# Row tables in pieces during the projections, and joined output halves in the attention

## The chip, the cores and the metric

The kernel runs on one core of a Trainium2 chip. The metric is the device time of one execution in microseconds, as the median over runs. The core has TensorE (PE; its weight loads are PEld), VectorE (DVE), ScalarE (ACT), GpSimd (POOL) and SyncE (SP), which issues all DMAs of this kernel on one queue; 16 DMA engines carry them out.

## What is computed

An attention block with relative position bias and a residual, on x of shape 2 x 64 x 48 x 512 (two images, 3072 positions, 8 heads of 64 channels), all in float32:

```python
x_flat = _gn(x).reshape(b, s, d)
qkv = x_flat @ w_qkv
q, k, v = ...
attn = jnp.einsum('bhqd,bhkd->bhqk', q, k) * scale
bias = rel_row_tab[rel_row] + rel_col_tab[rel_col]
attn = softmax(attn + bias)
out = jnp.einsum('bhqk,bhkd->bhqd', attn, v) @ w_out
x + out
```

The bias of a query and a key is one entry of a row table plus one of a column table. Group normalisation has 32 groups of 16 channels per image.

## The kernel before

It has three stages. Float32 products are made of fp32r halves: a value is rounded (hi), the remainder is kept (lo), and hi x hi, hi x lo and lo x hi are added up in PSUM.

**Projections.** x is normalised and multiplied with w_qkv in 12 tiles of 512 positions (`over_tiles`, L258: some tiles stand in a hardware loop). A tile has 12 steps of 12 matmuls (L577): eight for Q and K, four for V. For Q and K, ScalarE writes the rounded part from PSUM (L748), VectorE the remainder (L996), into four rotating stages, and SyncE stores them to DRAM scratch (L316); V takes one copy (L752) and a store (L323). At the head of a tile VectorE and ScalarE normalise and split x for the next tile. GpSimd waits for the whole stage to end (`projection_over`).

**Attention.** 8 heads x 12 groups (6 per image) of 512 queries, 96 groups in all. `over_heads` writes out head 0 and head 7 and loops three times over a pair of heads. A group has six batches k of two key pairs s; keys are in three column blocks. In a batch TensorE makes, in this order, one max unit (L595), the scores of two pairs (L629 to L640), a second max unit, and the products with V of the two pairs before (L659); at batch 3 it adds the key sums of the previous group (L670). A max unit is a rough score tile of 128 queries, two halves in two PSUM banks; VectorE adds the bias to it and keeps the maximum (L1048), 14 units ahead of use (`LEAD`), and TensorE fills the same banks again only after that. SyncE writes the maxima into q_rows by small DMAs (L374). ScalarE takes the exponential (L780) into eight rotating buffers pT, GpSimd adds them up over the key pairs (L886, 11 adds a group), and TensorE multiplies them with V.

The bias enters the scores by a further matmul (L640) against `rows`: five tables per head, one per distance of column blocks, 63 partitions x 1792, which hold row and column entries in rounded and remainder form. Tables 0 to 2 of head 0 are made ahead of the attention by GpSimd (sums, L861), ScalarE (rounding, L766) and VectorE (remainder, L1031), between the first max units. All others are made during the attention, in four parts each: VectorE sums (L1019), ScalarE rounds (L766), VectorE subtracts (L1031). `ROW_BUILDS` fixes the batches: (8, 3), (10, 3) and (11, 2) for the next head, (0, 3) and (2, 3) for the head itself. Their inputs are three small loads per head (`load_row_tables`). A bfloat16 bias for the maxima is made in columns by ScalarE (L784) in the groups from 1 on.

A product with V has two halves, one for each of two key tiles, on PSUM partitions 0 to 63 and 64 to 127 of one bank. At the end of a group ScalarE copies both (`stage_o`, L792) and SyncE stores both (`store_o`, L381). The products of the next group wait for that copy.

**Output.** 12 tiles of 512 positions. SyncE loads both halves (`load_o`, L422), the inverse sums, broadcast (L429), and x (L435); GpSimd adds the halves (L919), VectorE multiplies (L1108), ScalarE rounds (L843), VectorE takes the remainder (L1110), TensorE does 48 matmuls (L718), VectorE adds x (L1119), SyncE stores (L531). Two buffers rotate. The loads of tile n + 2 are issued after the add of tile n, and after the store of tile n - 1.

Of the kernel before, what the change touches and what calls it, by code (L numbers as in the profile page):

```python
# [16 lines left out]
CB = 16  # L17
# [51 lines left out]
ROW_BUILDS = {(8, 3): (0, 1), (10, 3): (1, 1), (11, 2): (2, 1), (0, 3): (3, 0), (2, 3): (4, 0)}  # L69
LOW_PARTS = 4  # L70
FIRST_ROWS = 3
# [5 lines left out]
ROWS_USED = {0: (8, 0), 1: (10, 0), 2: (11, 4), 3: (0, 0), 4: (0, 0)}  # L77
# [5 lines left out]
def batch_after(gg, k, n):  # L83
    return divmod(gg * NK + k + n, NK)
# [19 lines left out]
def attention_kernel(nc, xT, w_qkv, w_out, row_win, col_win, row_rows, col_rows, col_less, neg_lo,  # L104
                     onehots, avg_in, outT):
    with ExitStack() as ctx:  # L106
# [10 lines left out]
        o_dram = nc.dram_tensor("o_scratch", [NIT, 2, D, S + 16], F32).ap()  # L117
        sum_dram = nc.dram_tensor("sum_scratch", [B, HEADS, S], F32).ap()
        inv_dram = nc.dram_tensor("inv_scratch", [B, HEADS, S], F32).ap()

        with ExitStack() as one:
# [7 lines left out]
            small = sb("small", [128, 336], F32, one)  # L129
            avg = small[:, 0:128]  # L130
# [4 lines left out]
        with ExitStack() as two:  # L135
            bias = sb("bias", [128, 2, ND, UR * CB], BF16, two)
            rows = sb("rows", [128, ND, WR * CB], F32R, two)
            rows_sum = sb("rows_sum", [128, WR * CB], F32, two)
# [10 lines left out]
            o_stage = sb("o_stage", [128, GQ], F32, two)  # L149
# [4 lines left out]
            rrow_t = sb("rrow_t", [128, WR], F32, two)  # L154
            rcol_t = sb("rcol_t", [128, ND, CB], F32, two)
            rless_t = sb("rless_t", [128, ND, CB], F32, two)
            neg_lo_t = sb("neg_lo_t", [128, 1], F32, two)
# [5 lines left out]
        n_rows = WR * CB  # L163
        p_flat = pT.rearrange("p a h n -> p (a h n)")
        sums_of = [rows_sum[:], p_flat[:, 0:n_rows], p_flat[:, 2 * 2 * GQ:2 * 2 * GQ + n_rows]]
        with ExitStack() as three:
            wo_sb = sb("wo_sb", [128, CT, C], F32, three)
            o_in = [sb("o_in0", [128, CT, 2, TT], F32, three)]
            inv_bc = [sb("inv_bc0", [128, CT, TT], F32, three)]
            o_in.append(sb("o_in1", [128, CT, 2, TT], F32, three))  # L170
# [37 lines left out]
        rows_in = sem("rows_in")  # L208
# [49 lines left out]
        def over_tiles(eng, tile, between=None):  # L258

            for b in range(B):  # L260
                def pair(i, ends):
                    for par in range(2):
                        t = 2 * i + par
                        tile(b * NTT + t, b, t, par,
                             (b, t + 1) if not (ends and par) else (b + 1, 0) if b + 1 < B else None)
                if b == 0:

                    tile(0, 0, 0, 0, (0, 1))
                    if between:
                        between()  # L270
                    tile(1, 0, 1, 1, (0, 2))
                with eng.Fori(1 if b == 0 else 0, NTT // 2 - 1) as i:
                    pair(i, False)
                pair(NTT // 2 - 1, True)
# [14 lines left out]
        def projection_over(eng):  # L289

            eng.wait_ge(proj_done, PROJ0 + NM * B * NTT)
            for s in range(4):
                eng.wait_ge(qk_stored[s], QKST0 + 32 * 2 * B * NTT)
                eng.wait_ge(v_stored[s], VST0 + 16 * B * NTT)

# [3 lines left out]
        def _(sp):  # L299
# [10 lines left out]

            def store(n, b, t, par, following):
                for m in range(8):
                    sp.wait_ge(lo_done, LO0 + 8 * n + m + 1)
                    dram = q_dram if m < 4 else k_dram
                    for hh in range(2):
# [4 lines left out]
                        ).then_inc(qk_stored[m % 4], 16)  # L320
                for s in range(4):
# [6 lines left out]
            over_tiles(sp, store)  # L328
# [37 lines left out]
            def load_row_tables(h):  # L366
                sp.dma_start(rrow_t[:], row_rows[h]).then_inc(rows_in, 16)
                sp.dma_start(rcol_t[:], col_rows[h]).then_inc(rows_in, 16)
                sp.dma_start(rless_t[:], col_less[h]).then_inc(rows_in, 16)
# [813 lines left out]
```

## Time and profile before

| | us |
|---|---|
| median of 3 runs | 3543.27 |
| lowest, highest | 3535.6, 3545.55 |
| profiled execution, its own time | 3536.98 |
| span of that execution | 3535.2 |
| projections end (last V evacuation) | about 445 |
| first scores | 498.9 |
| attention ends (last key sums) | about 3298 |

The page gives each engine's busy time as a share of the span. Such a share is a mean over three unlike stages, and a busy PE counts matmuls that overlap. So the stages are read one by one: by busy time in a stretch, by what ended a wait, and by the times at which the same event comes back.

### The profile page before, as it was taken

To read this page: it belongs to the slowest core of one execution; us is meant where nothing else is said; L and a number is where in the kernel's file an instruction comes from. 1 tells how busy PE (TensorE), PEld (TensorE's weight loads), DVE (VectorE), ACT (ScalarE), POOL (GpSimd) and SP (SyncE) were. 2 spreads that over 40 slices of the span, in tenths; PEclk is the share of its full clock that TensorE was granted. 3 is DMA by queue.
4 is the path that set the end of the run, shared out by engine and by line. 5 is a ranking of instruction groups with operands and counts; after the bars stand their busy time and mean duration, and the time that the engine had idled before them with its cause. 6 is when DMAs were issued, how large, how long until landed. Compare 5 with 4: busy or idle time off the path is not lost. (4 is left out here: it accounts for less than half of the span.)

```text
span 3535.2 us, 64306 instructions
## 1 busy us (share of the span) xinstructions
PE 3219.5 (91%) x22280; PEld 2003.1 (57%) x22280; DVE 2198.2 (62%) x3316; ACT 1756.1 (50%) x2123; POOL 2654.6 (75%) x1082
## 2 busy tenths in 40 slices
PE   4999949999999999989999999899999999999567
PEld 3888825555555555555555555555555555555455
DVE  6332267568656865786578657865786578654233
ACT  2222226754774477447744774477457744444110
POOL 0000058999998899989988998899989988999422
PEclk9999969999999999999999999999999999999788
DMA  6655621211121112011202120212020202021898
GB/s 226 176 155 158 172 62 32 57 35 49 33 61 27 51 33 61 24 53 33 61 24 56 28 61 24 57 28 61 24 61 24 62 23 59 24 56 33 197 285 236
DMA packets 276319, 263.27 MB, mean 74 GB/s; under 512 B 174480, under 2 KB 175504, under 8 KB 274960
## 3 DMA queue, kind: packets, MB, share of 16 engines
q1 hardware_dynamic: 275984, 258.99, 26.8%
q8 instruction: 188, 3.08, 0.4%
q14 instruction: 147, 1.20, 0.1%
HBM read 157.65 MB, written 101.06 MB: 73 GB/s over the span
## 5 line engine op out<-in xcount | busy, mean ns | idle before, releaser
L886 POOL TENSOR_TENSOR acc_p<-acc_p,pT 128x1024 f32<-128x1024 f32 x864 | 2104.3, 2436 | 182.5 <-ACT pT L780 107.8
L1048 DVE CUSTOM_DVE_ANT_0 junk<-ps,bias 128x1024 bf16<-128x1024 f32 x1152 | 1410.6, 1225 | 835.1 <-PE ps L595 823.9
L780 ACT ACTIVATE pT<-ps 128x1024 f32<-128x1024 f32 x1152 | 1117.4, 1022 | 1024.7 <-PE ps L640 1014.9
L659 PE MATMUL ps<-pT,v_sb 128*64 128x512 f32 x4608 | 1116.6, 605 | 0.0
L640 PE MATMUL ps<-q_rows,rows 63*128 63x256 f32 x4608 | 920.4, 280 | 0.0
L631 PE MATMUL ps<-q_hi,k_st 64*128 64x512 f32 x2304 | 914.4, 397 | 0.0
L629 PE MATMUL ps<-q_hi,k_st 64*128 64x512 f32 x2304 | 911.5, 396 | 0.1
L633 PE MATMUL ps<-q_rows,k_st 64*128 64x512 f32 x2304 | 901.3, 391 | 0.0
L640 PEld LDWEIGHTS ps<-q_rows,rows 63*128 63x128 f32 x4608 | 868.0, 188 | 23.0
L595 PE MATMUL ps<-k_max,q_hi 64*128 64x512 f32 x2304 | 549.9, 462 | 175.7 <-DVE maxes L1048 155.0
L595 PEld LDWEIGHTS ps<-k_max,q_hi 64*128 64x128 f32 x2304 | 280.1, 185 | 626.3 <-DVE maxes L1048 559.2
L659 PEld LDWEIGHTS ps<-pT,v_sb 128*64 128x64 f32 x4608 | 279.7, 136 | 471.9 <-issue 354.1
L629 PEld LDWEIGHTS ps<-q_hi,k_st 64*128 64x128 f32 x2304 | 428.4, 186 | 68.4 <-ACT pT L780 4.1
L633 PEld LDWEIGHTS ps<-q_rows,k_st 64*128 64x128 f32 x2304 | 428.8, 186 | 23.2
L631 PEld LDWEIGHTS ps<-q_hi,k_st 64*128 64x128 f32 x2304 | 430.7, 187 | 0.0
L784 ACT ACTIVATE bias<-row_t,col_t 128x120 bf16<-128x120 f32 x560 | 376.3, 921 | 0.4
L848 POOL MEMSET ones<- 128x32 f32 x1 | 0.1, 125 | 447.8 <-DMA v_scratch<-v_stage 447.8
L886 POOL TENSOR_TENSOR acc_p<-pT 128x1024 f32<-128x1024 f32 x96 | 229.4, 2390 | 52.8 <-ACT pT L780 46.9
L886 POOL TENSOR_TENSOR acc<-acc_p,pT 128x1024 f32<-128x1024 f32 x96 | 237.6, 2475 | 8.8
L1031 DVE SCALAR_TENSOR_TENSOR rows<-rows,neg_lo_t,rows_sum 64x448 fp32r<-64x448 f32 x152 | 237.8, 1565 | 7.7 <-ACT rows L766 2.4
L1019 DVE TENSOR_TENSOR rows_sum<-rrow_t,rcol_t 64x448 f32<-64x448 f32 x148 | 216.8, 1465 | 5.3
L919 POOL TENSOR_TENSOR o_raw<-o_in 128x2048 f32<-128x2048 f32 x12 | 55.0, 4580 | 157.4 <-DMA o_in<-o_scratch 156.1
(71 smaller groups left out, 2231.3 us busy)
## 6 DMA issues: line engine op xcount, KB each, us to landing
q_scratch<-qk_stage SPq DMA_DIRECT2D x96, 256.0 KB, 3.8
k_scratch<-qk_stage SPq DMA_DIRECT2D x96, 256.0 KB, 3.2
q_hi<-q_scratch SPq DMA_DIRECT2D x192, 128.0 KB, 2.8
k_st<-k_scratch SPq DMA_DIRECT2D x48, 512.0 KB, 3.9
o_scratch<-o_stage SPq DMA_DIRECT2D x96, 256.0 KB, 2.1
o_in<-o_scratch SPq DMA_DIRECT2D x96, 256.0 KB, 12.6
x_sb<-in_xT SPq DMA_DIRECT2D x8, 1536.0 KB, 10.4
v_scratch<-v_stage SPq DMA_DIRECT2D x48, 256.0 KB, 2.6
```

The costliest lines, as they stand in the source:

```text
L595: mm = nc.tensor.matmul(banks[:, half, :], q_hi[at, gl % 3, t * 128:(t + 1) * 128], k_max[at, gl // NG % B, c, :], start=True, stop=True)
L629: nc.tensor.matmul(ps[:, up, :], k_hi, q_hi[0:D, q_at, :], start=i < 2, stop=False, skip_group_check=True)
L631: nc.tensor.matmul(ps[:, low, :], k_lo, q_hi[D:128, q_at, :], start=i < 2, stop=False, skip_group_check=True)
L633: mm = nc.tensor.matmul(ps[:, up, :], k_hi, q_rows[0:D, par, :], start=False, stop=i >= 2, skip_group_check=True)
L640: mm = nc.tensor.matmul(ps[:, low, qb * n:(qb + 1) * n], rows[D:KB, c_low - g // 2 + NCB - 1, row * CB:row * CB + 128], q_rows[D:KB, par, ...
L659: mm = nc.tensor.matmul(ps_o[half * D:(half + 1) * D, :], v_sb[:, j, :], pT[:, pair_buffer(at, s), half, :], start=(s == 0), stop=(s == NP ...
L780: nc.scalar.activation(pT[:, pair_buffer(gg, s)], ps[:, bank:bank + 2, :], ACT.Exp).then_inc(exp_done, 1)
L784: nc.scalar.activation(bias[:, odd, d, :].rearrange("p (u j) -> p u j", j=CB)[:, :, j], row_t[:], ACT.Identity, bias=col_t[:, d, j:j + 1]) ...
L886: nc.gpsimd.tensor_tensor(dst[:], src, pT[:, pair_buffer(gg, s)], ALU.add).then_inc(pool_added, 1)
L1019: nc.vector.tensor_tensor(rows_sum[D:128].rearrange("p (u j) -> p u j", j=CB)[:, at], rrow_t[D:128, at].unsqueeze(2).to_broadcast([D, us, ...
L1031: nc.vector.scalar_tensor_tensor(out=r, in0=r.bitcast(F32), scalar=neg_lo_t[D:128], in1=sums[D:128, at], op0=ALU.mult, op1=ALU.add).then_i ...
L1048: nc.vector.tensor_tensor_reduce(out=junk[:, c, :], in0=banks.rearrange("p a n -> p (a n)"), in1=bias[:, (odd + gl // HG) % 2, cb - c + NC ...
```

## The change

Projections: GpSimd makes all 40 row tables there, two tables at a time on 128 partitions and in four pieces per pair (80 pieces of 128 x 448), with one sum buffer. ScalarE rounds a piece behind the evacuation of a step of Q or K (`round_piece`), VectorE writes the remainder behind its own (`low_piece`), SyncE stores it to DRAM scratch (`store_piece`) behind that step's stores; this goes on in tiles 1 to 10, a piece in each of eight steps. GpSimd starts a sum only when the remainder of the piece before is written. The tile loop is written out in full. Attention: finished tables are loaded from DRAM (`load_rows`) in place of the builds, the first five behind K and V at the start. ScalarE copies only the upper half of a group's outputs, VectorE adds the lower half from PSUM (`join_o`) behind the first max unit of batch 1, one joined half is stored, and the products of the next group wait for the join. Output: one half is loaded, GpSimd's add is gone, and the loads of tile n + 2 wait for the multiply of tile n.

```diff
+            def store_piece(q):
+                p, part = divmod(q, ROW_PARTS)
+                sp.wait_ge(rows_ready, q + 1)
+                sp.dma_start(
+                    rows_dram[2 * p:2 * p + 2].rearrange("t r n -> (t r) n")[
+                        :, part * UP * CB:(part + 1) * UP * CB],
+                    pieces[:, q % 2].bitcast(F32)).then_inc(rows_stored[q % 2], 16)
+                if part == ROW_PARTS - 1 and p + 2 < ROW_PAIRS:
+                    load_pair(p + 2)
...
+            def load_rows(h, n):
+                sp.dma_start(rows[D:128, ROW_ORDER[n], :].bitcast(F32), rows_dram[h * ND + n]).then_inc(rows_in[n], 16)
...
             for c in BLOCKS[0]:
                 load_k(0, 0, c)
+                load_rows(0, ROW_ORDER.index(c + NCB - 1))
             for c in BLOCKS[0]:
                 load_v(0, 0, c)
+            for n in range(NCB, ND):
+                load_rows(0, n)
...
+                    if gg == 8 and not last:
+                        load_rows(h + 1, 0)
+                    if gg == 10 and not last:
+                        load_rows(h + 1, 1)
+                    if gg == 0 and not first:
+                        load_rows(h, 3)
+                        load_rows(h, 4)
...
+                        if b == 1:
+                            load_rows(nh, 2)
...
                 if s == 0:
-                    wait(pe, o_staged, G)
+                    wait(pe, o_joined, G)
...
+            def round_piece(q):
+                act.wait_ge(rows_summed, q + 1)
+                wait(act, rows_stored[q % 2], 16 * (q // 2))
+                nc.scalar.activation(pieces[:, q % 2], piece_sum[:], ACT.Copy).then_inc(rows_rounded, 1)
...
-                wait(act, o_stored, 16 * G)
-                nc.scalar.activation(o_stage[:], ps_o, ACT.Copy).then_inc(o_staged, 1)
+                wait(act, o_joined, G)
+                nc.scalar.activation(o_stage[:], ps_o[D:128], ACT.Copy).then_inc(o_staged, 1)
...
+                wait(pool, rows_ready, q)
+                nc.gpsimd.tensor_tensor(
+                    piece_sum.rearrange("p (u j) -> p u j", j=CB),
+                    row[:, part * UP:(part + 1) * UP].unsqueeze(2).to_broadcast([128, UP, CB]),
+                    col.unsqueeze(1).to_broadcast([128, UP, CB]), ALU.add).then_inc(rows_summed, 1)
...
+            def low_piece(q):
+                dve.wait_ge(rows_rounded, q + 1)
+                r = pieces[:, q % 2]
+                V.scalar_tensor_tensor(out=r, in0=r.bitcast(F32), scalar=neg_lo_t[:], in1=piece_sum[:],
+                                       op0=ALU.mult, op1=ALU.add).then_inc(rows_ready, 1)
...
+            def join_o(h, gg):
+                G = HG * h + gg
+                dve.wait_ge(o_staged, G + 1)
+                wait(dve, o_stored, 16 * G)
+                nc.vector.tensor_tensor(o_sum[:], ps_o[0:D], o_stage[:], ALU.add).then_inc(o_joined, 1)
...
+                            if (k, i) == (1, 0) and not (first and gg == 0):
+                                join_o(h, gg - 1)
...
-                sp.dma_start(o_dram[it, :, :, g * GQ:(g + 1) * GQ].rearrange("l d n -> (l d) n"), o_stage[:]
+                sp.dma_start(o_dram[it, :, g * GQ:(g + 1) * GQ], o_sum[:]
...
-                nc.gpsimd.tensor_tensor(o_raw[:, par], o_in[par][:, :, 0, :], o_in[par][:, :, 1, :], ALU.add
-                                        ).then_inc(o_joined, 1)
...
-                nc.vector.tensor_tensor(o_raw[:, par], o_raw[:, par], inv_bc[par][:], ALU.mult).then_inc(o_scaled, 1)
+                nc.vector.tensor_tensor(o_raw[:, par], o_in[par][:], inv_bc[par][:], ALU.mult).then_inc(o_scaled, 1)
```

## Rows read from the trace of the kernel before

**Rows 1.** Page, busy time of the engines with their shares of the span.
```profile
PE 3219.5 (91%) x22280; PEld 2003.1 (57%) x22280; DVE 2198.2 (62%) x3316; ACT 1756.1 (50%) x2123; POOL 2654.6 (75%) x1082
```
**Rows 2.** Windows, projections: stretch, length, busy us (instructions) by engine, PEclk, DMA, GB/s.
```profile
125.00:165.00 40.00, 40.00 (x178) 33.14 (x177) 11.88 (x17) 10.39 (x16) 0.00 (x0) 1.00 0.64 169
```
**Rows 3.** Timeline, ScalarE, one projection step: start, length, instruction, idle before and releaser.
```profile
167.50 0.60 ACT L748 ACTIVATE qk_stage<-ps 128x512 fp32r<-128x512 f32 x1 [2.12 <-PE ps L577]
```
**Rows 4.** Timeline, SyncE: output stores of groups 0, 15, 19 and 93 (of 96).
```profile
537.59 0.35 SPq L381 DMA_DIRECT2D o_scratch<-o_stage  x1
...
971.85 0.36 SPq L381 DMA_DIRECT2D o_scratch<-o_stage  x1
...
1080.23 0.37 SPq L381 DMA_DIRECT2D o_scratch<-o_stage  x1
...
3237.79 0.34 SPq L381 DMA_DIRECT2D o_scratch<-o_stage  x1
```
**Rows 5.** Waits over the span: who <- for whom, us in total, times, longest.
```profile
PE ps L595 <- DVE maxes L1048: 155.0, 247, 8.4
...
ACT qk_stage L748 <- DMA q_scratch<-qk_stage: 16.9, 4, 12.8
```
**Rows 6.** Chain that ended last, output phase: start, length, what.
```profile
3393.12 4.60 POOL o_raw L919
...
3411.97 4.59 POOL o_raw L919
...
3515.82 13.99 PE ps L718 x48
```
**Rows 7.** Windows, output phase, columns as in rows 2.
```profile
3400.00:3500.00 100.00, 68.76 (x247) 54.35 (x248) 39.64 (x36) 11.45 (x6) 22.99 (x5) 0.84 1.06 284
```
**Rows 8.** Single lines of VectorE: ns min/median/max of an instruction, first and last start.
```profile
L1019 DVE TENSOR_TENSOR rows_sum<-rrow_t,rcol_t x148: 622/1412/2672, 512.5 to 3030.7; 64x448 f32<-64x448 f32 x148
...
L1031 DVE SCALAR_TENSOR_TENSOR rows<-rows,neg_lo_t,rows_sum x152: 1129/1428/3865, 468.5 to 3046.6; 64x448 fp32r<-64x448 f32 x152
...
L1048 DVE CUSTOM_DVE_ANT_0 junk<-ps,bias x1152: 1162/1225/1227, 461.3 to 3253.7; 128x1024 bf16<-128x1024 f32 x192
```
**Rows 9.** Timeline, GpSimd in a group without a build.
```profile
1028.23 22.10 POOL L886 TENSOR_TENSOR acc_p<-acc_p,pT 128x1024 f32<-128x1024 f32 x9
```
**Rows 10.** Waits in 1521 to 1556 us, at the back edge of the loop.
```profile
PEld ps L595 <- issue: 3.7, 2, 3.5
```
**Rows 11.** Lines by form: instructions, busy us, mean ns of one, idle before.
```profile
L1119 DVE TENSOR_TENSOR y_out<-ps,x_in 128x512 f32<-128x512 f32 x48 | 30.1, 683 | 9.9 <-PE ps L718 9.9
...
L861 POOL TENSOR_TENSOR pT<-rrow_t,rcol_t 64x1792 f32<-64x1792 f32 x2 | 6.7, 3330 | 0.3
L1031 DVE SCALAR_TENSOR_TENSOR rows<-rows,neg_lo_t,pT 64x448 fp32r<-64x448 f32 x8 | 5.1, 684 | 0.1
```
**Rows 12.** Timeline, batches 0 and 1 of a group without a build.
```profile
1025.26 0.60 ACT L792 ACTIVATE o_stage<-ps 128x512 f32<-128x512 f32 x1 [0.71 <-PE ps L659]
...
1025.71 1.23 DVE L1048 CUSTOM_DVE_ANT_0 junk<-ps,bias 128x1024 bf16<-128x1024 f32 x1 [1.07 <-PE ps L595]
...
1027.61 0.20 PEld L659 LDWEIGHTS ps<-pT,v_sb 128*64 128x64 f32 x4 [0.25 <-issue]
...
1027.83 1.23 DVE L1048 CUSTOM_DVE_ANT_0 junk<-ps,bias 128x1024 bf16<-128x1024 f32 x1 [0.88 <-PE ps L595]
```
**Rows 13.** Timeline between projections and attention.
```profile
458.67 8.10 SPq L346 DMA_DIRECT2D v_sb<-v_scratch  x3
...
460.32 1.65 PE L595 MATMUL ps<-k_max,q_hi 64*128 64x512 f32 x6 [15.42 <-DMA k_max<-k_scratch]
...
498.89 0.31 PEld L629 LDWEIGHTS ps<-q_hi,k_st 64*128 64x128 f32 x1
```
**Rows 14.** Page, DMA issues: count, KB each, median us from issue to landing.
```profile
k_st<-k_scratch SPq DMA_DIRECT2D x48, 512.0 KB, 3.9
...
k_max<-k_scratch SPq DMA_DIRECT2D x32, 384.0 KB, 5.1
```

More of the change, by code:

```diff
@@ L80, with row_piece @@
 ADDS = NP - 1
-def batch_after(gg, k, n):
-    return divmod(gg * NK + k + n, NK)
+def row_piece(n, m):
+    if n in ROW_TILES and m < 8:
+        yield (n - ROW_TILES[0]) * 8 + m
 def bias_columns(gg, k):
@@ L129, in attention_kernel @@
             small = sb("small", [128, 336], F32, one)
+            pair_t = sb("pair_t", [128, 2, WR + 2 * CB], F32, one)
+            piece_sum = sb("piece_sum", [128, UP * CB], F32, one)
+            pieces = sb("pieces", [128, 2, UP * CB], F32R, one)
+            neg_lo_t = sb("neg_lo_t", [128, 1], F32, one)
             avg = small[:, 0:128]
@@ L207, in attention_kernel @@
         bias_in = sem("bias_in")
-        rows_in = sem("rows_in")
+        pair_in = [sem(f"pair_in{k}") for k in range(2)]
+        neg_lo_in = sem("neg_lo_in")
+        rows_stored = [sem(f"rows_stored{k}") for k in range(2)]
+        rows_in = [sem(f"rows_in{n}") for n in range(ND)]
         bias_ready = sem("bias_ready")
@@ L256, in wait, with over_tiles @@
                 eng.wait_ge(s, value)
[L258 to L274, printed above, removed]
+        def over_tiles(tile, between=None):
+            for n in range(B * NTT):
+                b, t = divmod(n, NTT)
+                tile(n, b, t, n % 2, divmod(n + 1, NTT) if n + 1 < B * NTT else None)
+                if n == 0 and between:
+                    between()
         def over_heads(eng, head):
@@ L294, in projection_over @@
                 eng.wait_ge(v_stored[s], VST0 + 16 * B * NTT)
+            for par in range(2):
+                eng.wait_ge(rows_stored[par], 16 * ROW_PAIRS * ROW_PARTS // 2)
         block = ctx.enter_context(nc.Block())
@@ L320, in store @@
                         ).then_inc(qk_stored[m % 4], 16)
+                    for q in row_piece(n, m):
+                        store_piece(q)
                 for s in range(4):
@@ L468, in head @@
                         load_bias_tables(h + 1)
-                    if gg == 5 and not last:
-                        sp.wait_ge(rows_summed, LOW_PARTS * ND * (h + 1))
-                        load_row_tables(h + 1)
+                    if gg == 8 and not last:
[5 more added lines that the diff above has]
+                        load_rows(h, 4)
                     if last and gg == HG - 1:
@@ L821, in head @@
                                 bias_column(1 - odd, d, j)
-                        for at, (n, ahead) in ROW_BUILDS.items():
-                            if batch_after(*at, 1) == (gg, k) and not (ahead and last):
-                                used, more = ROWS_USED[n]
-                                wait(act, pair_filled, NP * (HG * h + used) + more)
-                                round_rows(ND * (h + ahead) + n, ROW_ORDER[n])
             over_heads(act, head)
@@ L846, in _ @@
         def _(pool):
+            for q in range(ROW_PAIRS * ROW_PARTS):
+                p, part = divmod(q, ROW_PARTS)
+                row, col, less = (pair_t[:, p % 2, i:j] for i, j in ((0, WR), (WR, WR + CB), (WR + CB, WR + 2 * CB)))
+                if part == 0:
+                    pool.wait_ge(pair_in[p % 2], 48 * (p // 2 + 1))
+                    nc.gpsimd.tensor_tensor(col, col, less, ALU.subtract).then_inc(cols_less, 1)
+                    pool.wait_ge(cols_less, p + 1)
+                wait(pool, rows_ready, q)
[3 more added lines that the diff above has]
+                    col.unsqueeze(1).to_broadcast([128, UP, CB]), ALU.add).then_inc(rows_summed, 1)
             projection_over(pool)
@@ L1065, in _ @@
                 max_unit(0, 0, w // NU, w % NU, ps[:, 2 * (w % 3):2 * (w % 3) + 2, :], early=True)
-                if w >= NCB and w < NCB + FIRST_ROWS * LOW_PARTS // 2:
-                    for part in range(2):
-                        n, p = divmod(2 * (w - NCB) + part, LOW_PARTS)
-                        low_rows(n, ROW_ORDER[n], p)
             dve.wait_ge(onehots_set, 1)
@@ L1120, in add_x @@
                                             ALU.add).then_inc(out_added, 1)
+            dve.wait_ge(sums_ready, NGROUPS)
+            for par in range(2):
+                dve.wait_ge(max_row_in[par], 16 * GT * NGROUPS // 2)
+            dve.wait_ge(pair_used, NP * NGROUPS)
             low_o(0)
```

155 lines of the change are left out of this document (46 added, 109 removed).

## The prediction

> **What bounds the kernel now.** I read the page's engine shares first: TensorE is busy 91% of the span and GpSimd 75% [rows 1], so three stages have to be told apart. In the projections (tiles 1 to 11, to about 445 us) TensorE fills the whole stretch while VectorE and ScalarE are under a third busy and GpSimd does nothing [rows 2]; one step there takes 0.60 + 2.12 = 2.72 us, at whose end ScalarE waits for TensorE [rows 3]. In the attention I took the store of each group's outputs (L381) as a clock. Between the stores of group 0 and group 93 lie 93 intervals, 3237.79 - 537.59 = 2700.2 us, or 29.03 us each; but the four from group 15 to 19, in the middle of a head, take (1080.23 - 971.85)/4 = 27.095 us [rows 4]. I went through all intervals: the long ones (28.1 to 34.7 us) are the eight of each head in which VectorE builds row tables, the other four are always 27.1, although bias columns are made and K and V reloaded in them. The wait that ends last in the long ones is TensorE's for the maxima of VectorE, 155 us by itself [rows 5]. In the output phase the chain alternates between a GpSimd add and 14 us without a releaser, 18.85 us a tile (3411.97 - 3393.12) [rows 6]; there the DMA engines are busy throughout and move 284 GB/s [rows 7]. So: TensorE, then TensorE disturbed by VectorE, then DMA.
>
> **Attention: the builds leave.** 152 rounding remainders and 148 sums of VectorE (L1031, L1019; 1.4 us each at the median) [rows 8], their 38 ScalarE copies and the three table loads per head leave. If every interval falls to 27.095 us, 93 of them take 2519.8 us: 180.4 us less. What can be late next? GpSimd: nine adds take 22.10 us without a gap [rows 9], 2.456 us each, eleven a group make 27.0 us. That is only 0.1 below TensorE's 27.1, so no interval gets shorter than the clean ones, but none is held up either. One kind of stall isn't VectorE's: at the loop's back edge (heads 2 and 4) TensorE's queue waits 3.5 us for nothing that the profile shows [rows 10]. Two such stay: 7 us kept. Group 0, ahead of the first store, has one build; I count its gain at nothing (bound 4 us).
>
> **Attention: the join.** Per group ScalarE's copy keeps its length (it halves the partitions, not the columns), and VectorE gains one add of 64x512 with one operand in PSUM, one in SBUF. The nearest row is the output add of that form, 683 ns [rows 11]; 96 of them are 66 us of VectorE, which has the room. But products of pair 0 now wait for it. In a clean group the copy starts at 1025.26 and takes 0.60, VectorE's maximum of that step runs 1025.71 to 1026.94, the products' weights load at 1027.61 and the next maximum starts at 1027.83 [rows 12]. The join goes behind the first maximum: 1026.94 + 0.05 + 0.68 = 1027.67, and about 0.08 more to TensorE, 1027.75: 0.15 us after the products would start, and just ahead of the next maximum, so nothing queued behind it on VectorE is late. 0.15 x 95 = 14 us. It can't gain, as products never start earlier. Its upper bound depends on whether GpSimd, which is running all the time, holds the join: VectorE's adds with both operands in SBUF took 622 to 2672 ns, the maxima with one operand in PSUM 1162 to 1227 in all 1152 cases [rows 8]. The join is of the second kind, so I take 0.15, up to 0.3 (29 us); the first kind is a rival. On SyncE the store of outputs now waits some 1.7 us longer; behind it stand a V load and the second maximum's DMA, which need it later than that.
>
> **Projections: the pieces.** 80 pieces of 128x448, eight in each of tiles 1 to 10. Each costs a GpSimd sum (3.33 us for 1792 columns, a quarter is 0.83), a ScalarE copy (under the 0.60 of 512 columns) and a VectorE remainder (684 ns where GpSimd is idle, as it is here, since it waits for that remainder) [rows 3, 11]. In a chain with about 0.2 for semaphores: 0.83 + 0.60 + 0.68 + 0.2 = 2.3 us, under the step of 2.72. ScalarE then has 1.2 and VectorE 1.4 us of work in 2.72; VectorE starts each tile late, after normalising the next, and catches up. Behind the waiting round stands the next evacuation; four V steps without a piece and eight PSUM banks take up what slips. On SyncE each piece adds a store, each pair three small loads, to two stores a step. DMA is at 64% there [rows 2]; 80 x 0.23 MB = 18.4 MB at 284 GB/s is 65 us, some 20 points more. I count nothing; the cover gone, the nearest row is the 16.9 us that evacuations now wait for stores [rows 5]. A gain is excluded, as TensorE is busy in all 40 of 40 us. The removed loop of tiles is worth nothing for the same reason.
>
> **Between the stages.** The first maxima run at 460.3, the first scores at 498.9 [rows 13], 38.6 us for 14 maxima because remainders stand between them. Without these, 14 x 1.225 [rows 8] and four small reductions, some 1.2 with their waits, end at 479.5. But instead of 56 to 40 KB of inputs, five finished tables (2.29 MB) are queued on the same DMA queue behind K, two of them behind V, and all ahead of the DMAs of the first maxima (SyncE is in order). Today the last V load is issued at 466.8 (458.67 + 8.10) [rows 13]; at 284 GB/s the tables take 8 us more, but they go to 64 partitions only, and such loads are slower: 384 KB of k_max land after 5.1 us, 512 KB of k_st on all partitions after 3.9 [rows 14], a ratio of 1.8 per byte, so 8 to 14.5 us. The queue is empty at 475 to 481, and a landing of some 3 us follows: the scores can start at 479.5 to 484. I take 482: 17 us gained, with bounds of 10 and 20.
>
> The Trainium skill, "SBUF — State Buffer", Door 1: The DMA port swizzle, says that partitions 64 to 127 reach only 8 of the 16 DMA ports, 196 GB/s in its measurement of a 64-partition transfer, against 328 for all partitions. By that the tables take an estimated 11.7 us instead of 8.1 and the sum moves by some 3 us; the trace agrees in kind (5.1 against 3.9 us). Inside the attention the other 35 tables are loaded one to two groups ahead of their use or further, so there nothing waits.
>
> **Output phase.** Per tile the DMAs move 2.10 (both halves) + 1.05 + 1.05 + 1.05 = 5.24 MB, at 284 GB/s 18.5 us, as read; with one half 4.19 MB, 14.8 us. Eleven tiles are loaded after the attention: 11 x 3.7 = 41 us less. For that the chain has to fit: multiply, copy, remainder and add follow one another in about 9 us; TensorE took 13.99 us for 48 matmuls in the last tile [rows 6], close below 14.8. GpSimd's 4.6 us add leaves the chain too, but the multiply also waits for the inverses, which land about as much later: bounds 30 and 46.
>
> **Sum.** The profiled execution took 3536.98 us (span 3535.2). 3537 - 17 - (180 - 7 - 14) - 41 = 3320. The median of the three timed runs is 6 us above it, within their spread. Least: 3537 - 20 - 4 - 180 - 46 = 3287. Most: 3537 - 10 - (180 - 10 - 29) - 30 = 3356, with the 6 us 3362.
>
> **Rivals.** (a) The join is held by GpSimd: it takes L1019's median of 1412 ns, 0.73 us more, 95 times: 3320 + 70 = 3390. For it: GpSimd runs without a gap [rows 9]; against it: the maxima. (b) Slower than before: the same mechanism at its dearest, the join waiting out a whole GpSimd add in every group. The gain without the join is 231 us, so it decides from 2.4 us a group; L1031 reached 3865 ns [rows 8], which would hold the products 3.3 us: 3320 - 14 + 95 x 3.3 = 3620. (c) The output phase keeps its period, because TensorE at 14 us a tile and the order on SyncE, not bytes, take over: 3361. For it: the 13.99. Against: DMA is full. (d) The pieces do hold up evacuations: 80 ScalarE rounds of 0.55 us land on the path, 44 us: 3364. (e) The long intervals aren't due to VectorE but to something else in those groups, and stay: 3320 + 159 = 3479. Against it stands that the last head, which builds two tables instead of five, is long only in the groups around these two builds.
>
> **How the numbers follow.** Forecast 0.64, (a) 0.10, (b) 0.03, (c) 0.10, (d) 0.08, (e) 0.05. The range of 3285 to 3364 holds the forecast's own bounds and (c) and (d), 0.82. About 0.3% (11 us) is what a measurement tells from no change: faster in all cases but (b), 0.96; within 0.01, where small parts of several meet; slower 0.03.
>
> **What would show it.** Intervals of 27.1 to 27.3 us between output stores in all groups but the two at the back edge; joins of 0.68 us; first scores at about 482; projections ending at 445; output tiles 15 us apart with DMA still full. Wrong: joins over 1 us, TensorE idle in the projections, scores waiting for the first maxima's DMA beyond 484, tiles at 18 us.

## The result, and the profile after

The changed kernel takes 3308.7 us (median of 4 runs, 3303.71 to 3312.57) against 3543.69 us of the kernel before, run beside it on the same chip: a ratio of 0.934, 95% interval 0.9319 to 0.9361. The forecast was 3320. The profiled execution took 3311.51 us, its span is 3309.7; the span before was 3535.2, so 225.5 us are gone. This is where they went, by the same five marks in both traces:

| stretch | before us | after us | gained | forecast |
|---|---|---|---|---|
| start to first scores | 498.89 | 482.98 | 15.9 | 17 |
| first scores to store of group 0 | 38.70 | 34.65 | 4.0 | 0 |
| 93 intervals between stores of groups 0 and 93 | 2700.20 | 2524.72 | 175.5 | 159 |
| store of group 93 to first output multiply | 67.41 | 74.21 | -6.8 | 0 |
| first output multiply to the end | 230.0 | 193.1 | 36.9 | 41 |

**Engines and stages.** First the page's line of busy times, the counterpart of [rows 1].
```profile
PE 3155.9 (95%) x22280; PEld 1976.7 (60%) x22280; DVE 1830.9 (55%) x3177; ACT 1724.3 (52%) x2163; POOL 2614.5 (79%) x1166
```
VectorE lost 367 us of work; TensorE has the same 22280 instructions, and its share rose to 95%. Then the windows of a stretch of the projections and of one of the output phase, to be laid beside [rows 2] and [rows 7] (stretch, length, busy us and instructions of PE, PEld, DVE, ACT, POOL; PEclk, DMA, GB/s).
```profile
125.00:165.00 40.00, 40.00 (x179) 33.10 (x178) 18.39 (x28) 14.62 (x25) 10.33 (x13) 1.00 0.84 223
3180.00:3280.00 100.00, 76.47 (x294) 60.68 (x295) 46.55 (x41) 12.98 (x7) 0.00 (x0) 0.90 1.06 269
```
In the projections TensorE is still busy for all of the 40 us although VectorE has 6.5 us more work in them, ScalarE 4.2 and GpSimd 10.3, and DMA went from 0.64 to 0.84. In the output phase the DMA engines are as full as before, but move 269 GB/s instead of 284.

**The price of the new operations**, lines by form (instructions, busy us, mean ns of one, idle before and releaser):
```profile
L871 POOL TENSOR_TENSOR piece_sum<-pair_t 128x448 f32<-128x448 f32 x80 | 76.1, 951 | 277.8 <-DVE pieces L1007 277.8
...
L1048 DVE TENSOR_TENSOR o_sum<-ps,o_stage 64x512 f32<-64x512 f32 x96 | 65.1, 678 | 32.6 <-ACT o_stage L817 32.6
...
L1007 DVE SCALAR_TENSOR_TENSOR pieces<-pieces,neg_lo_t,piece_sum 128x448 fp32r<-128x448 f32 x80 | 54.7, 683 | 134.3 <-ACT pieces L767 134.3
L767 ACT ACTIVATE pieces<-piece_sum 128x448 fp32r<-128x448 f32 x80 | 46.2, 577 | 161.7 <-DMA rows_scratch<-pieces 126.2 <-POOL piece_sum L871 35.4
```
The join takes 678 ns, the piece 0.95 + 0.58 + 0.68 us. New is what the last line ends with: ScalarE waits 126 us for stores of earlier pieces (there are two piece buffers). An evacuation stands behind each such round, and TensorE doesn't notice.

**Between the stages**, the timeline of SyncE and TensorE, to be laid beside [rows 13].
```profile
458.38 14.32 SPq L364 DMA_DIRECT2D v_sb<-v_scratch  x3
472.74 1.81 SPq L386 DMA_DIRECT2D rows<-rows_scratch  x2
474.66 2.47 SPq L391 DMA_DIRECT2D q_rows<-neg_max  x4
...
482.98 0.76 PE L652 MATMUL ps<-q_hi,k_st 64*128 64x512 f32 x1 [4.09 <-DMA q_rows<-neg_max]
```
SyncE is busy for 14.32 us with the first head's V loads instead of 8.10, with three tables queued ahead of them, between the K loads; then come two more tables, and only then the maxima's DMAs, which TensorE waits for.

**Attention**, SyncE's stores of outputs, as in [rows 4]: group 0, the two groups around each back edge, and group 93.
```profile
517.63 0.51 SPq L398 DMA_DIRECT2D o_scratch<-o_sum  x1
...
1439.12 0.55 SPq L398 DMA_DIRECT2D o_scratch<-o_sum  x1
...
1468.93 0.55 SPq L398 DMA_DIRECT2D o_scratch<-o_sum  x1
...
2092.23 0.55 SPq L398 DMA_DIRECT2D o_scratch<-o_sum  x1
...
2121.14 0.56 SPq L398 DMA_DIRECT2D o_scratch<-o_sum  x1
...
3042.35 0.53 SPq L398 DMA_DIRECT2D o_scratch<-o_sum  x1
```
All long intervals are gone: nearly every one of the 93 is 27.06 to 27.14 us (a few reach 27.28), apart from the back edges with 1468.93 - 1439.12 = 29.81 and 28.91. The mean is (3042.35 - 517.63)/93 = 27.15.

**The join in its place**, timeline of VectorE and TensorE's weight loads around batch 1, as in [rows 12].
```profile
1274.57 1.23 DVE L1031 CUSTOM_DVE_ANT_0 junk<-ps,bias 128x1024 bf16<-128x1024 f32 x1 [1.07 <-PE ps L618]
1275.72 0.08 DVE L1031 DVE_READ_ACCUMULATOR2_ANT maxes<- 128x1 f32 x1
1275.72 0.68 DVE L1048 TENSOR_TENSOR o_sum<-ps,o_stage 64x512 f32<-64x512 f32 x1
...
1276.47 0.20 PEld L682 LDWEIGHTS ps<-pT,v_sb 128*64 128x64 f32 x4 [0.25 <-DVE o_sum L1048]
...
1276.68 1.23 DVE L1031 CUSTOM_DVE_ANT_0 junk<-ps,bias 128x1024 bf16<-128x1024 f32 x1 [0.29 <-PE ps L618]
```
The products' weights load 1276.47 - 1274.57 = 1.90 us after the maximum starts. Before it was 1027.61 - 1025.71 = 1.90 too [rows 12]. The join starts when the maximum's accumulator read starts, not when it ends, and that is enough to cost nothing.

**The end of the attention**, GpSimd's timeline: a group in the loop, a group of head 7, and its last additions; then VectorE's first and last output multiply.
```profile
2425.06 22.07 POOL L900 TENSOR_TENSOR acc_p<-acc_p,pT 128x1024 f32<-128x1024 f32 x9
...
2777.39 22.57 POOL L900 TENSOR_TENSOR acc_p<-acc_p,pT 128x1024 f32<-128x1024 f32 x9
...
3085.55 19.76 POOL L900 TENSOR_TENSOR acc_p<-acc_p,pT 128x1024 f32<-128x1024 f32 x8 [0.43 <-POOL acc_p L900]
3105.45 2.34 POOL L900 TENSOR_TENSOR acc<-acc_p,pT 128x1024 f32<-128x1024 f32 x1
...
3116.56 2.28 DVE L1082 TENSOR_TENSOR o_raw<-o_in,inv_bc 128x2048 f32<-128x2048 f32 x1
...
3286.50 2.29 DVE L1082 TENSOR_TENSOR o_raw<-o_in,inv_bc 128x2048 f32<-128x2048 f32 x1 [6.51 <-DMA inv_bc<-inv_scratch]
```
The last store of outputs is issued at 3091.86, but GpSimd's last addition ends at 3107.79; the key sums, the inverses and the first multiply have to wait for it. From the last store to the first multiply it is 24.70 us, before it was 3305.20 - 3285.92 = 19.28. Eleven multiplies later stands the last: (3286.50 - 3116.56)/11 = 15.45 us a tile, before (3509.16 - 3305.20)/11 = 18.54.

### The profile page after: what moved, and what is told of

Same layout as the page of the kernel before. It is cut to its first block and busy times, and to the rows that moved or that the text cites. A ratio compares the mean times of both kernels' runs of the same rounds, so it can differ in the third digit from the quotient of the medians.

```text
span 3309.7 us, 64209 instructions
## 1 busy us (share of the span) xinstructions
PE 3155.9 (95%) x22280; PEld 1976.7 (60%) x22280; DVE 1830.9 (55%) x3177; ACT 1724.3 (52%) x2163; POOL 2614.5 (79%) x1166
## 5 line engine op out<-in xcount | busy, mean ns | idle before, releaser
L900 POOL TENSOR_TENSOR acc_p<-acc_p,pT 128x1024 f32<-128x1024 f32 x864 | 2058.6, 2383 | 84.5 <-POOL acc_p L900 3.4
L618 PEld LDWEIGHTS ps<-k_max,q_hi 64*128 64x128 f32 x2304 | 295.4, 185 | 448.8 <-DVE maxes L1031 376.4
L618 PE MATMUL ps<-k_max,q_hi 64*128 64x512 f32 x2304 | 531.9, 449 | 27.7 <-DMA k_max<-k_scratch 13.4
L656 PEld LDWEIGHTS ps<-q_rows,k_st 64*128 64x128 f32 x2304 | 425.1, 185 | 24.7
L871 POOL TENSOR_TENSOR piece_sum<-pair_t 128x448 f32<-128x448 f32 x80 | 76.1, 951 | 277.8 <-DVE pieces L1007 277.8
L900 POOL TENSOR_TENSOR acc<-acc_p,pT 128x1024 f32<-128x1024 f32 x96 | 228.9, 2384 | 8.8
L600 PE MATMUL ps<-x_hi,w_hi 128*128 128x512 f32 x384 | 150.9, 393 | 8.2 <-DVE x_lo L983 7.9
L600 PE MATMUL ps<-x_lo,w_hi 128*128 128x512 f32 x384 | 150.5, 392 | 0.0
L600 PE MATMUL ps<-x_hi,w_lo 128*128 128x512 f32 x384 | 150.4, 392 | 0.0
```

The lines of the kernel that those rows point to most:

```text
L600: mm = nc.tensor.matmul(bank, lhs, rhs, start=(k == 0), stop=(k == len(steps) - 1))
L618: mm = nc.tensor.matmul(banks[:, half, :], q_hi[at, gl % 3, t * 128:(t + 1) * 128], k_max[at, gl // NG % B, c, :], start=True, stop=True)
L656: mm = nc.tensor.matmul(ps[:, up, :], k_hi, q_rows[0:D, par, :], start=False, stop=i >= 2, skip_group_check=True)
L871: nc.gpsimd.tensor_tensor(piece_sum.rearrange("p (u j) -> p u j", j=CB), row[:, part * UP:(part + 1) * UP].unsqueeze(2).to_broadcast([128, ...
L900: nc.gpsimd.tensor_tensor(dst[:], src, pT[:, pair_buffer(gg, s)], ALU.add).then_inc(pool_added, 1)
```

## The experiments

The first theory was the forecast's: builds off VectorE are the gain in the attention, one loaded half is the gain in the output phase, and the join is nearly free because its operand is in PSUM. The rivals were that the join or GpSimd takes over the pace, and that the pieces are hidden only by luck. Times are set against 3311.5, the profiled execution of the changed kernel, where a run has a single time.

**One part alone: the tables without the join.** `rows_only` keeps the pieces and takes back the join, with its copy, its store and GpSimd's addition in the output phase:
```diff
-                nc.scalar.activation(o_stage[:], ps_o[D:128], ACT.Copy).then_inc(o_staged, 1)
+                nc.scalar.activation(o_stage[:], ps_o, ACT.Copy).then_inc(o_staged, 1)
...
-                            if (k, i) == (1, 0) and not (first and gg == 0):
-                                join_o(h, gg - 1)
...
+                nc.gpsimd.tensor_tensor(o_raw[:, par], o_in[par][:, :, 0, :], o_in[par][:, :, 1, :], ALU.add
+                                        ).then_inc(o_joined, 1)
```


> The row tables are made in pieces during the projections, but the outputs take their old way: both halves copied, stored, loaded, and added by GpSimd in the output phase. If the builds are what made the intervals between output stores long, they are 27.09 us here too (93 of them 2525 us), and only the output phase goes back: tiles 18.8 us apart, some 37 us more than the changed kernel, 3346 us. If the join had a part in the shorter attention (by its half-size stores, say), the intervals are longer than 27.1 us and the time is above 3360 us.

Measured: 3357.85 us (median of 4), ratio to before 0.9486, 95% 0.9464 to 0.9508. The intervals are 27.09 to 27.10 us in most groups, as with the join, and all 93 take 2525.6 us against 2524.7, so the join neither costs nor gains anything in the attention. Between the profiled executions of this and the changed kernel lie 3352.6 - 3309.7 = 42.9 us, of which the last store of outputs has only 2.0 (3093.85 against 3091.86). The rest is the output phase, whose chain alternates again as in [rows 6]:
```profile
3167.99 4.60 POOL o_raw L929
...
3225.90 4.60 POOL o_raw L929
```
(chain of `rows_only`: start, length, what.) A tile takes some 19.3 us there, (3225.90 - 3167.99)/3; over all eleven it is 18.95.

**The other part alone: the join without the tables.** `join_only` is the kernel before with `join_o`, the half copy, the half store and the half load, and its row builds left in place:
```diff
-                wait(act, o_stored, 16 * G)
-                nc.scalar.activation(o_stage[:], ps_o, ACT.Copy).then_inc(o_staged, 1)
+                wait(act, o_joined, G)
+                nc.scalar.activation(o_stage[:], ps_o[D:128], ACT.Copy).then_inc(o_staged, 1)
...
+                            if (k, i) == (1, 0) and not (first and gg == 0):
+                                join_o(h, gg - 1)
```


> Only the join is taken over; the row tables are built during the attention as before. If the two parts add up, the attention keeps its 2700 us for 93 intervals, the output phase shortens by some 37 us, and the time is 3507 us. A rival: where VectorE is already late (a group with a build), the join stands behind sums and remainders, and the products wait for it: up to 1.4 us in each of some 56 groups, up to 80 us, so 3510 to 3590 us and intervals of 32 us and more.

Measured: 3522.1 us (median of 4), ratio 0.9943, 95% 0.9921 to 0.9965. The 93 intervals are 23 us longer than before (3263.74 - 540.43 = 2723.3). The four undisturbed intervals of a head stay at 27.1. Among the others a typical long one goes from 30.6 us to 31.9, while the shorter ones between them fall from 28.2 to 27.1; the 23 us are what is left over all. Here are three stores with long intervals between them, in SyncE's timeline:
```profile
1181.25 0.54 SPq L382 DMA_DIRECT2D o_scratch<-o_sum  x1
...
1213.13 0.55 SPq L382 DMA_DIRECT2D o_scratch<-o_sum  x1
...
1244.98 0.55 SPq L382 DMA_DIRECT2D o_scratch<-o_sum  x1
```
So the same join is free where TensorE sets the pace and is paid for in the stretches in which VectorE does. From the last store to the end the kernel gains 38.5 us (3285.92 to 3535.2 before, 3310.84 to 3521.6 here). Therefore the two parts don't add up: 3544.32 - 3357.85 = 186 and 3544.32 - 3522.1 = 22 make 208 of the 235 us between the medians. The tables make room for the join.

**Who sets 27.09 us?** `half_add` lets GpSimd add one of the eleven pairs only half:
```diff
-                nc.gpsimd.tensor_tensor(dst[:], src, pT[:, pair_buffer(gg, s)], ALU.add).then_inc(pool_added, 1)
+                new = pT[:, pair_buffer(gg, s)]
+                if s == 5:
+                    nc.gpsimd.tensor_tensor(dst[:, 0], src[:, 0], new[:, 0], ALU.add).then_inc(pool_added, 1)
+                else:
+                    nc.gpsimd.tensor_tensor(dst[:], src, new, ALU.add).then_inc(pool_added, 1)
```


> One of GpSimd's eleven adds of a group (pair 5) takes only the first of the two key tiles, so half a pair is left out of the softmax sums. GpSimd then needs about 1.1 us less in a group, 25.9 instead of 27.1. If TensorE sets the pace (six batches of 4.42 and 0.57 for the key sums), intervals stay at 27.09 us and GpSimd gets gaps of about 1 us a group. If GpSimd sets it, intervals fall by up to 1.1 us, to 26.0, and the time by up to 100 us.

Measured: 3290.97 us. The intervals stay at 27.09, and GpSimd now stops about once a group for ScalarE, as this row of its timeline shows:
```profile
1252.05 7.31 POOL L904 TENSOR_TENSOR acc_p<-acc_p,pT 128x1024 f32<-128x1024 f32 x3 [1.01 <-ACT pT L805]
```
GpSimd doesn't set the pace in the loop. But the kernel is still 20 us faster. The last store stands at 3091.28, only 0.6 us earlier; from there to the first multiply (3104.58) it is 13.3 us, not 24.7: GpSimd's backlog at the end of the attention costs these 11.4. The other 8.5 us lie in the output phase, which the edit doesn't touch, and are no more than what runs of the changed kernel differ by (3303.71 to 3312.57).

**Where is the join's edge?** `join_two` makes the addition twice, the first time into a tile that nobody reads:
```diff
+            o_low = sb("o_low", [D, GQ], F32, two)
...
+                nc.vector.tensor_tensor(o_low[:], ps_o[0:D], o_stage[:], ALU.add)
                 nc.vector.tensor_tensor(o_sum[:], ps_o[0:D], o_stage[:], ALU.add).then_inc(o_joined, 1)
```


> The addition on VectorE is made twice per group, the first time into a tile that nobody reads (the result is unchanged). In the changed kernel the join (0.68 us) starts at 1275.72, when the accumulator read of the step before it starts, and ends at 1276.40; the products' first weight load starts at 1276.47, at the same 1.90 us after the step's start as in the kernel before (1025.71 to 1027.61). So the join is either just at the edge of what the products wait for, or the products wait for something else and there is room. Theory A (at the edge: the products are held by the join, and TensorE, which sets the 27.09 us, has no slack to take it up): a second addition of 0.68 us moves the products by about 0.65 us in each of 96 groups, the steps are 27.7 us long, and the whole is about 3311 + 62 = 3373. GpSimd's work per group (11 additions, 27.06 us inside the loop) would then have 0.6 us of slack and lose its backlog at the end, some 8 us back: 3365. Theory B (there is room): the intervals stay at 27.09 and the time at 3311.

Measured: 3359.17 us; 27.67 us between stores in nearly all groups, 0.58 more. Timeline of VectorE, then of TensorE:
```profile
1265.14 0.08 DVE L1032 DVE_READ_ACCUMULATOR2_ANT maxes<- 128x1 f32 x1
1265.14 0.68 DVE L1049 TENSOR_TENSOR o_low<-ps,o_stage 64x512 f32<-64x512 f32 x1
1265.74 0.67 DVE L1050 TENSOR_TENSOR o_sum<-ps,o_stage 64x512 f32<-64x512 f32 x1
1266.34 1.21 DVE L1032 CUSTOM_DVE_ANT_0 junk<-ps,bias 128x1024 bf16<-128x1024 f32 x1
```
```profile
1266.47 1.94 PE L683 MATMUL ps<-pT,v_sb 128*64 128x512 f32 x8 [0.51 <-DVE o_sum L1050]
```
The second addition starts 0.60 us after the first, and 0.58 of that shows in each interval: theory A, with 0.58 in place of 0.65. The join stands exactly at the edge, and what comes on top of it is paid for almost in full. 93 x 0.58 = 54 us, and the last store is 3145.81 - 3091.86 = 54 us later. GpSimd now has time to keep up: from the last store to the first multiply (3160.75) it is 14.9 us, not 24.7. Of the whole 48 us remain (3359.2 - 3311.5).

**Is PSUM what makes the join cheap?** In `sbuf_join` ScalarE copies both halves, so VectorE adds two operands from SBUF:
```diff
-                nc.scalar.activation(o_stage[:], ps_o[D:128], ACT.Copy).then_inc(o_staged, 1)
+                nc.scalar.activation(o_stage[:], ps_o[D:128], ACT.Copy)
+                nc.scalar.activation(o_low[:], ps_o[0:D], ACT.Copy).then_inc(o_staged, 1)
...
-                nc.vector.tensor_tensor(o_sum[:], ps_o[0:D], o_stage[:], ALU.add).then_inc(o_joined, 1)
+                nc.vector.tensor_tensor(o_sum[:], o_low[:], o_stage[:], ALU.add).then_inc(o_joined, 1)
```


> ScalarE copies both halves, into two tiles of the same partitions, and the join adds them from SBUF. If the join is cheap because one operand is in PSUM, and GpSimd holds VectorE where both are in SBUF, the joins here take what the sums of the kernel before took, 0.6 to 2.7 us, 1.4 at the median, the products wait some 0.7 us and more, and intervals are 27.8 us or longer (65 us and more in all). If the operands don't matter, joins take 0.6 to 0.7 us and intervals stay at 27.1 to 27.2 us; the second copy of 0.6 us ends about when the maximum does.

Measured: 3378.57 us, intervals of 27.7 to 28.2. The line of the join alone (ns min/median/max):
```profile
L1050 DVE TENSOR_TENSOR o_sum<-o_low,o_stage x96: 678/1425/2891, 518.0 to 3169.1; 64x512 f32<-64x512 f32 x96
```
The same 64 x 512 addition starts from 678 ns, which is what nearly every join takes in the changed kernel (677 to 683), but has a median of 1425 and reaches 2891, less than a GpSimd addition (2.38) more. One join in VectorE's timeline, and the addition beside it in GpSimd's:
```profile
1276.27 1.64 DVE L1050 TENSOR_TENSOR o_sum<-o_low,o_stage 64x512 f32<-64x512 f32 x1
```
```profile
1274.96 2.40 POOL L902 TENSOR_TENSOR acc_p<-pT 128x1024 f32<-128x1024 f32 x1
```
The join ends at 1277.91, some half a us after GpSimd's addition (1277.36). Rival (a) of the forecast thus had the right price, 1.41 us, but for a join with both operands in SBUF, which the changed kernel doesn't make. The Trainium skill, "SBUF — State Buffer", Who interferes with whom, says that a VectorE instruction with two SBUF inputs contends with a GpSimd instruction that reads SBUF, and one with at most one SBUF input, outside the two-port performance modes, doesn't. The two kernels agree with both halves of that. (ScalarE's second copy is also new in this kernel. In this group it ends at 1275.78, ahead of the join, which starts 1.15 us after its maximum as in the changed kernel; for the whole 67 us the two weren't separated.)

**How far does the cover of the pieces reach?** `dense_pieces` makes two pieces per step in tiles 1 to 5, in place of one in tiles 1 to 10:
```diff
-ROW_TILES = range(1, 11)
+ROW_TILES = range(1, 6)
...
-        yield (n - ROW_TILES[0]) * 8 + m
+        for i in range(2):
+            yield (n - ROW_TILES[0]) * 16 + 2 * m + i
```


> The same 80 pieces, but two in each step, so that they are done in tiles 1 to 5. A piece is a chain over GpSimd, ScalarE and VectorE of some 2.3 us by the prediction, two are longer than the step of 2.72 us, so the cover is gone: eight steps need 8 x 4.6 = 37 us where a tile has 32.6, and some 4 us a tile or 20 us in all come onto TensorE's path; more where the two piece buffers wait for their stores (4.0 us to landing). If the chain has more cover than that, the projections still end at 445 us.

Measured: 3377.85 us, 66 more. Up to the first store of outputs it is 72.6 us more (590.18 instead of 517.63); the attention is as in the changed kernel, with 2.5 us more, nearly all at the back edges, and behind the store of group 93 this execution was 8.8 us shorter. The window that stands above for the changed kernel, and five rounds of ScalarE in it:
```profile
125.00:165.00 40.00, 30.36 (x127) 23.49 (x126) 17.18 (x24) 13.68 (x24) 12.95 (x16) 0.99 0.65 183
```
```profile
147.23 0.58 ACT L768 ACTIVATE pieces<-piece_sum 128x448 fp32r<-128x448 f32 x1 [2.59 <-DMA rows_scratch<-pieces]
...
149.59 0.58 ACT L768 ACTIVATE pieces<-piece_sum 128x448 fp32r<-128x448 f32 x1 [1.78 <-POOL piece_sum L872]
...
152.01 0.58 ACT L768 ACTIVATE pieces<-piece_sum 128x448 fp32r<-128x448 f32 x1 [1.36 <-POOL piece_sum L872]
...
154.37 0.58 ACT L768 ACTIVATE pieces<-piece_sum 128x448 fp32r<-128x448 f32 x1 [1.78 <-POOL piece_sum L872]
...
157.99 0.58 ACT L768 ACTIVATE pieces<-piece_sum 128x448 fp32r<-128x448 f32 x1 [2.55 <-DMA rows_scratch<-pieces]
```
Four pieces take 157.99 - 147.23 = 10.76 us, 2.69 each. Sixteen a tile are 43 us, ten more than the tile's 12 steps of 2.72. Five tiles make 52 of the 72.6 us. The rest wasn't worked out; in the four stretches of 40 us from 165 to 325 us, in which TensorE now has gaps, its mean granted clock was 0.87 to 0.91, where it was 1.00 in the changed kernel. One piece per step, with four steps a tile that have none, is hidden; two aren't.

**The back edges.** `heads_out` writes all heads out:
```diff
-            head(0, 0, True, False)
-            with eng.Fori(0, HEADS // 2 - 1) as i:
-                head(2 * i + 1, 1, False, False)
-                head(2 * i + 2, 0, False, False)
-            head(HEADS - 1, 1, False, True)
+            for h in range(HEADS):
+                head(h, h % 2, h == 0, h == HEADS - 1)
```


> The loop over pairs of heads is written out; nothing else changes. The two long intervals that are left (29.8 and 28.9 us, at the back edges) are then 27.1 like all others, 4.5 us less in all. If they have another cause, they stay; if instructions fetched for the first time cost more than those of a loop, other intervals get longer.

Measured: 3354.22 us, 43 more. The two long intervals are gone, as expected. But after the first 17 groups nearly all others go from 27.09 to between 27.75 and 28.1. The waits of the whole span show who is late:
```profile
ACT pT L802 <- POOL acc_p L897: 234.4, 320, 1.7
...
ACT pT L802 <- POOL acc L897: 118.3, 81, 1.8
```
In the changed kernel ScalarE waits only 20 us for GpSimd's additions. GpSimd's timeline gives the reason:
```profile
2910.34 22.59 POOL L897 TENSOR_TENSOR acc_p<-acc_p,pT 128x1024 f32<-128x1024 f32 x9
```
Nine additions take 22.59 us here, and 22.07 in the loop of the changed kernel. A single one takes 2384 ns at the median in both; what grew is the space between them, (22.07 - 9 x 2.384)/8 = 0.08 us in the loop, (22.59 - 9 x 2.384)/8 = 0.14 in written-out code. Eleven times 0.06 is 0.7 us a group, and 27.06 becomes 27.76. So GpSimd is the pace as soon as its code isn't in a loop. The row at 2777.39 shown above, 22.57 us, is the same thing in head 7 of the changed kernel, which is written out: there GpSimd falls back by 27.76 - 27.09 = 0.67 us a group. Its last addition of a group starts 0.98 us after the output store at the start of head 7 (2772.35 against 2771.37), and 7.68 us after it ten groups later (3050.03 against 3042.35). Head 0 of the changed kernel is written out too: there the same distance goes from 3.02 us ahead of the store in group 0 (514.61 against 517.63) to 4.64 behind it in group 11 (820.47 against 815.83). In the loop it then hardly moves, 4.38 in group 34 (1443.50 against 1439.12), which makes GpSimd's margin there 0.01 us a group; only the two long intervals at the back edges shorten it. In the kernel before, behind the last group of head 7 with a build, GpSimd was 2.61 us ahead of the store (3072.57 against 3075.18), and by group 93 only 1.39 behind it (3239.18 against 3237.79): the long groups had given it time.

**A version without that backlog.** `tail_late` ends GpSimd's additions of the last group early, has TensorE sum the last five pairs itself by further matmuls, and puts the first loads of two tables behind the first maxima's DMAs:
```diff
+LAST_ADD = 6
...
-            for n in range(NCB, ND):
-                load_rows(0, n)
             sp.wait_ge(onehots_set, 1)
             for t in range(GT):
                 set_max_row(0, 0, t)
+            for n in range(NCB, ND):
+                load_rows(0, n)
...
+                pairs = range(LAST_ADD + 1, NP) if last else ()
+                parts = [(pT[:, pair_buffer(gg, s)], half) for s in pairs for half in range(2)]
+                parts += [(acc, half) for half in range(2)]
```


> Two edits to the changed kernel. In the last group GpSimd adds only the pairs up to 6, and TensorE, idle by then, sums the other five straight from their buffers into the key sums. And the loads of tables 3 and 4 of the first head are issued behind the DMAs of the first maxima. If GpSimd is some seven adds behind when the last exponential is done, the output phase starts 9 to 11 us earlier; if the first scores wait only because those DMAs are queued behind the tables, they start at 479 instead of 483 us. Together 12 to 15 us less than the changed kernel, 3295 us. If the start of the output phase is tied to something else, or the queue is held by K, V and the first three tables alone, one or both gains are missing.

Measured: 3294.02 us (median of 5, 3289.94 to 3295.32), ratio to before 0.9279, 95% 0.9256 to 0.9303: it beats both kernels (it wasn't run beside the changed one, but the two intervals of the ratio to the kernel before don't meet). The timelines of SyncE and TensorE:
```profile
471.34 4.03 SPq L392 DMA_DIRECT2D q_rows<-neg_max  x4
475.41 1.24 SPq L387 DMA_DIRECT2D rows<-rows_scratch  x2
```
```profile
477.95 0.62 PE L653 MATMUL ps<-q_hi,k_st 64*128 64x512 f32 x1
...
3085.86 2.39 PE L699 MATMUL ps<-pT,ones 128*32 128x128 f32 x80
...
3090.94 0.64 PE L699 MATMUL ps<-acc,ones 128*32 128x128 f32 x16 [2.68 <-POOL acc L909]
```
The first scores come 5.0 us earlier, which is what the two tables in front of the maxima's DMAs had cost. From the last store (3087.32) to the first multiply (3099.22) it is 11.9 us instead of 24.7, for 2.39 us more of TensorE.

## Why the prediction was right or wrong

The forecast is 11 us above the median and 8.5 above the profiled execution, with misses of both signs: 20.5 us too little in the attention up to group 93, and 12 us too much elsewhere. That the sum comes so close is in part luck, as these misses cancel.

- **Builds leave, 180.4 us.** Right: the intervals fell to 27.1 and `rows_only` shows that the tables alone do this. TensorE's wait for the maxima [rows 5], by which the long intervals were put on VectorE, was the right reading, and rival (e) fell. Over the span of the changed kernel 11.5 of these 155 us are left:
```profile
PE ps L618 <- DVE maxes L1031: 11.5, 14, 3.0
```
- **The join, 14 us.** Mis-sized; it is 0. The step failed where it put the join behind the whole maximum, at 1026.94 + 0.05. It starts at the accumulator read, 1275.72 - 1274.57 = 1.15 us after the maximum's start, and not 1.28. That is 0.13 of the 0.15 us. That the join stands at an edge was right: `join_two` makes its products 0.58 us late. Its reason, an operand in PSUM, was right too (`sbuf_join`): the join takes 677 to 683 ns in all 96 groups, so rivals (a) and (b) fell.
- **Back edges, 7 us.** They kept (29.81 - 27.09) + (28.91 - 27.09) = 4.5. In the other runs that have the loop and intervals of 27.09 us, one keeps 1.7 to 3.9, so the 3.5 of the forecast lies within their scatter.
- **Group 0, nothing.** It gave 4.0, the bound that was named.
- **GpSimd, 0.1 us a group below TensorE, "none is held up".** Right in the loop (`half_add`), but with less margin than stated: the 22.10 us [rows 9] were divided by nine, and nine additions have eight spaces between them. One comes every (22.10 - 2.384)/8 = 2.46 us, and eleven take the whole 27.1. The step failed in head 7: it took this row of a group in the loop for all groups. In written-out code an addition comes every 2.52 us, a deficit of 0.67 a group, and the stretch behind group 93 lost 6.8 us, of which 5.4 lie between the last store and the first multiply. `heads_out` shows the mechanism in all heads, `tail_late` and `half_add` the price at the end.
- **Pieces, nothing.** Right, and rival (d) fell: TensorE is busy in 40.00 of 40 us, and the last V evacuation starts at 444.87, before at 444.94. The chain was 0.95 + 0.58 + 0.68 with what lies between, 2.36 us by two neighbouring rounds of `dense_pieces`, against 2.3 worked out. But the round's wait for the store before it, 126 us in all, wasn't in the sum; it leaves less cover than the forecast saw.
- **Lead-in, 17 us.** 15.9, with the scores at 482.98 instead of 482, and held by the DMAs of the maxima behind the tables, as named; `tail_late` shows that order to be worth 5.0. (The ratio per byte in [rows 14] is 1.74 and not 1.8, which takes some 0.4 us off the dearest case.) The Trainium skill, "SBUF — State Buffer", Door 1: The DMA port swizzle, would have the tables, which go to 64 partitions, slower than loads to all: 448 KB of a table land after 4.9 us at the median, 512 KB of k_st after 3.7, which agrees; no run here shows that the ports are the reason.
- **Output, 41 us.** 36.9, of which 34.0 lie in the eleven tiles and the rest behind the last multiply. The form was right, fewer bytes through a full DMA queue, and rival (c) fell. The step that failed is the rate: 4.19 MB take 15.45 us, 271 GB/s, where 284 was carried over from the kernel before. The other mix of transfers doesn't explain it, as `half_add` has the same output code and moves 295 GB/s with it (windows of `half_add`, columns as in [rows 7]):
```profile
3160.00:3260.00 100.00, 81.49 (x333) 64.84 (x332) 48.33 (x42) 13.40 (x7) 0.00 (x0) 0.95 1.06 295
```
A tile takes 14.67 us there, (3265.97 - 3104.58)/11, 14.66 in `dense_pieces`, and 15.55 in `tail_late`. The 14.8 of the forecast lies within what profiled executions of the same output code scatter; what sets the rate of each stays open.

## What to carry to other kernels

Work moved off an engine pays exactly as far as the next clock underneath: read that clock from the stretches that are already undisturbed, and then check the runner-up in every form of the code in which it runs, since a margin of 0.1 us or less in 27 doesn't survive a change of 0.06 in each of eleven instructions. An addition joined into a waiting chain is free up to an edge and costs nearly its full length beyond it (0.58 of 0.60 us here), so double it once to find where the edge is. And two changes to one engine should be measured alone and together: here 186 and 22 us make 235.

## What was not expected of the hardware

- The same GpSimd addition (128 x 1024, 2384 ns) comes every 2.46 us in a hardware loop and every 2.52 us in written-out code. Why the space between instructions grows from 0.08 to 0.14 us wasn't tried.
- VectorE starts the next instruction together with the accumulator read of the one before (both at 1275.72), and additions that follow one another overlap: two of 0.68 us start 0.60 apart.
- A full DMA queue isn't a fixed rate: at the same share of 1.06 the same output code moved 269 GB/s in the profiled execution of the changed kernel and 295 in that of `half_add`. Why wasn't found.
